# An attention stage written out in a straight line, with single-bank maximum tiles and one burst of value matmuls per position

**Trace summary.** How to read it: one execution, slowest core, us unless ns; L and a number is a source line. 1 busy time by engine, 2 the same in 40 slices (tenths; PEclk the granted TensorE clock), 3 DMA queues, 4 the chain that set the end, 5 groups by cost and what they waited for, 6 DMA issues and landing times. The chain is left out here.

```text
span 1146.9 us, 18863 instructions
## 1 busy us (share of the span) xinstructions
PE 989.0 (86%) x5702; PEld 420.3 (37%) x5702; DVE 860.1 (75%) x1308; ACT 716.3 (62%) x1507; POOL 211.2 (18%) x274
## 2 busy tenths in 40 slices
PE   2559667689999999999999899999999999974990
PEld 2559634112332322233332233232323233433990
DVE  4737679897888888688888788888888885654672
ACT  1147537206777777677777677777777776742870
POOL 2471477400000000000000000000000000117255
PEclk9999878658999999899999999999999999995995
DMA  9935316901201012010110101202111000025444
GB/s 281 218 120 142 101 37 211 278 35 43 44 2 43 22 23 45 2 44 8 36 44 1 45 4 41 44 1 44 26 19 44 1 2 3 1 86 161 148 142 118
DMA packets 96792, 77.80 MB, mean 68 GB/s; under 512 B 14505, under 2 KB 79045, under 8 KB 96709
## 3 DMA queue, kind: packets, MB, share of 16 engines
q1 hardware_dynamic: 92613, 68.32, 22.6%
q0 software_dynamic: 4096, 8.40, 2.4%
HBM read 43.96 MB, written 31.06 MB: 65 GB/s over the span
## 5 line engine op out<-in xcount | busy, mean ns | idle before, releaser
L1093 DVE TENSOR_REDUCE maxima<-turn 128x1 f32<-128x1024 f32 x512 | 603.0, 1220 | 127.6 <-PE turn L1057 127.6
L1225 ACT ACTIVATE shared<-scores 128x512 f32<-128x512 f32 x1004 | 546.7, 595 | 236.6 <-PE scores L1149 235.2
L1149 PE MATMUL scores<-q_stacks,k_stacks 99*128 99x512 bf16 x1004 | 344.8, 385 | 8.8 <-issue 6.1
L1057 PE MATMUL turn<-k_stacks,q_stacks 96*128 96x512 bf16 x1024 | 325.7, 401 | 19.7 <-DMA k_stacks<-k_parts 7.5
L1149 PEld LDWEIGHTS scores<-q_stacks,k_stacks 99*128 99x128 bf16 x1004 | 97.8, 98 | 309.3 <-ACT shared L1225 215.2
L1057 PEld LDWEIGHTS turn<-k_stacks,q_stacks 96*128 96x128 bf16 x1024 | 97.0, 99 | 146.0 <-DVE maxima L1093 40.4
L1162 PE MATMUL av<-shared,v_group 128*32 128x512 f32 x1024 | 138.1, 612 | 0.0
L1162 PE MATMUL av<-shared,rope_tables 128*32 128x512 f32 x1024 | 136.2, 604 | 0.0
L1328 POOL TENSOR_TENSOR maxima_negated<-zeros,maxima 128x32 f32<-128x32 f32 x16 | 4.0, 252 | 541.3 <-DVE maxima L1093 541.3
L384 POOL DMA_INDIRECT attn_tokens<-slots_out,slot_indices x64 | 64.4, 1006 | 74.4 <-DMA slots_out<-scratch 51.4
L267 POOL DMA_INDIRECT slots_in<-attn_tokens,slot_indices x64 | 64.4, 1006 | 63.1 <-DVE slot_indices L338 44.3
(11 more groups left out here) (153 smaller groups left out, 758.6 us busy)
## 6 DMA issues: line engine op xcount, KB each, us to landing
q_stacks<-q_parts SPq DMA_DIRECT2D x16, 576.0 KB
k_stacks<-k_parts SPq DMA_DIRECT2D x48, 192.0 KB
scratch<-slots_in SPq DMA_DIRECT2D x20, 384.0 KB, 3.6
slots_out<-scratch SPq DMA_DIRECT2D x20, 384.0 KB, 2.7
q_parts<-shared SPq DMA_DIRECT2D x18, 256.0 KB, 4.3
q_parts<-attn_tokens SPq DMA_DIRECT2D x18, 256.0 KB, 5.2
slots_in<-zeros SPq DMA_DIRECT2D x2, 1920.0 KB, 13.1
shared<-in_L_ffn_w_dram SPq DMA_DIRECT2D x2, 1792.0 KB, 11.1
```

What stands on the lines that cost most here:

```text
L1057: last = pe.matmul(out[:, c * HALF:(c + 1) * HALF], m.qs[0:SHIFT, uu, h, qt * P:(qt + 1) * P], m.ks[0:SHIFT, uu, h, c * HALF:(c + 1) * HAL ...
L1093: dve.tensor_reduce(m.maxima[:, uu % 2, j:j + 1], src[:, :], AX.X, ALU.max).then_inc(turn_free, 1)
L1149: pe.matmul(bank[:, :], m.ks[0:KROWS, u, h, s * P:(s + 1) * P], m.qs[0:KROWS, u, h, c * HALF:(c + 1) * HALF], start=True, stop=True).then_ ...
L1225: act.activation(m.probs[:, s % 2, h, c * HALF:(c + 1) * HALF], bank[:, :], ACT.Exp, scale=SCALE).then_inc(exp_done, 1)
```

**Timings so far.**

| | before |
|---|---|
| time, median of 3 runs | 1147.54 us (1145.8 to 1149.54) |
| profiled execution | 1149.05 us, span 1146.9 us |
| TensorE matmul busy | 989.0 us, 86% of the span |
| VectorE busy | 860.1 us, 75% |
| ScalarE busy | 716.3 us, 62% |
| TensorE busy from 265 to 960 us | 681.9 of 695 us, granted clock 0.99 |
| VectorE and ScalarE busy from 265 to 960 us | 567.3 us and 520.3 us |
| maxima, VectorE, 128x1024 from PSUM (L1093) | 512 of 1220 ns |
| exps, ScalarE, 128x512 from PSUM (L1225) | 1004 of 595 ns |
| VectorE operation on 128x512 from PSUM (L802, L803) | 683 and 679 ns |

**Task.**

```python
def _L0_attn_ref(x, w_qkv, w_out):       # B, L, D = 4, 1024, 128; H = 16, Dh = 8
    qkv = jnp.einsum('bld,ed->ble', x, w_qkv)
    q, k, v = jnp.split(qkv, 3, axis=-1)
    ...
    q = _rope(q)
    k = _rope(k)
    scores = jnp.einsum('blhd,bmhd->bhlm', q, k) * scale
    attn = jax.nn.softmax(scores, axis=-1)
    out = jnp.einsum('bhlm,bmhd->blhd', attn, v).reshape(B, L, D)
    return jnp.einsum('bld,ed->ble', out, w_out)

x = x + 0.5 * _L0_ffn_ref(_layernorm(x), ...)
x = x + _L0_attn_ref(_layernorm(x), ...)
x = x + 0.5 * _L0_ffn_ref(_layernorm(x), ...)
```

**Change tried.** Each maximum tile is one bank of 512 keys in place of two banks, four of them in rotation; VectorE takes twice as many maxima of half the length and joins the halves of a group with one further operation. The value matmuls of both halves of a position follow one another in one burst at the position's end, behind a wait for all eight exps of the position before. Scores and single maxima alternate in a new order. ScalarE's copy of the sums comes behind all eight exps of a position, no longer between them. The loop over the batch is gone: all 16 groups are written out. The score banks rotate through all 1024 scores in one list.

```diff
@@ -989,14 +989,16 @@
...
+    ITEMS = GH * LT * NC
+    PER_POS = GH * NC
...
-    ROUTES = {(4, 9): [("turn", 0)], (5, 0): [("turn", 1), ("project", 0)], (5, 9): [("turn", 2), ("project", 1)],
-              (6, 0): [("turn", 3), ("project", 2)], (6, 9): [("turn", 4), ("project", 3)],
-              (7, 0): [("turn", 5), ("project", 4)], (7, 9): [("project", 5)], (8, 0): [("sum", None)]}
-    route_bank = [m.mx[1][:, 0:HALF]]
+    ROUTES = {(4, 8): [("turn", 0)], (5, 0): [("turn", 1), ("project", 0)], (5, 8): [("turn", 2), ("project", 1)],
+              (6, 0): [("turn", 3), ("project", 2)], (6, 8): [("turn", 4), ("project", 3)],
+              (7, 0): [("turn", 5), ("project", 4)], (7, 8): [("project", 5)], (8, 0): [("sum", None)]}
+    turn_banks = [m.mx[i // 2][:, i % 2 * HALF:(i % 2 + 1) * HALF] for i in range(4)]
+    route_bank = [turn_banks[2]]
 
     def schedule(has_next, has_second):
 
         out = {p: [] for p in BODY_POS}
         for k, p in enumerate(BODY_POS):
             if k < LATE_POS and has_next:
-                out[p] += [("max", 1, EARLY + 4 * k + j) for j in range(4)]
+                out[p] += [("max", 1, EARLY + PER_POS * k + j) for j in range(PER_POS)]
             elif k >= LATE_POS and has_second:
-                out[p] += [("max", 2, 4 * (k - LATE_POS) + j) for j in range(4)]
+                out[p] += [("max", 2, PER_POS * (k - LATE_POS) + j) for j in range(PER_POS)]
         if has_next:
 
-            out[LATE_POS + 2].insert(2 if has_second else 0, ("shift", 1, 0))
-        out[LT + 1].insert(2 if has_second else 0, ("avt", 0, 0))
+            out[LATE_POS + 2].insert(5 if has_second else 0, ("shift", 1, 0))
+            out[LATE_POS + 2].insert(1 if has_second else 0, ("join", 1, 0))
+        out[LT + 1].insert(3 if has_second else 0, ("avt", 0, 0))
         if has_next and not has_second:
 
-        return [t for t in turns if t[0] != "shift"]
+        return [t for t in turns if t[0] not in ("join", "shift")]
 
     def first_turn(b, u):
 
-        short = EARLY - 2 * NC * (B - 1) if isinstance(b, int) and b == B - 1 and u == NG - 1 else 0
+        short = EARLY - 2 * NC * (B - 1) if b == B - 1 and u == NG - 1 else 0
         return FIRST + BODY * (NG * b + u) - short
 
+    def turn_bank(n):
+
+        return turn_banks[n % 4 if n < first_turn(B - 1, NG - 1) else 0]
+
     def place(b, u, ahead):
 
         return (b + 1, u + ahead - NG) if u + ahead >= NG else (b, u + ahead)
 
 
-    def turn_pe(pe, b, u, n, turn, slot):
+    def turn_pe(pe, b, u, n, turn):
         kind, ahead, j = turn
         bb, uu = place(b, u, ahead)
 
-        if not isinstance(n, int) or n >= 2:
-            pe.wait_ge(turn_free, n - 1)
-        out = m.mx[slot]
+        if n >= 4:
+            pe.wait_ge(turn_free, n - 3)
+        out = turn_bank(n)
         if kind == "max":
-            h, qt = j // LT, j % LT
+            h, qt, c = j // NC // LT, j // NC % LT, j % NC
             if j == 0:
                 pe.wait_ge(m.stack_loaded[uu], 64 * (bb + 1))
-            for c in range(NC):
-                last = pe.matmul(out[:, c * HALF:(c + 1) * HALF], m.qs[0:SHIFT, uu, h, qt * P:(qt + 1) * P],
-                                 m.ks[0:SHIFT, uu, h, c * HALF:(c + 1) * HALF], start=True, stop=True)
-                if c == 0:
-                    yield
+            last = pe.matmul(out, m.qs[0:SHIFT, uu, h, qt * P:(qt + 1) * P],
+                             m.ks[0:SHIFT, uu, h, c * HALF:(c + 1) * HALF], start=True, stop=True)
...
+        if kind == "join":
+
+            dve.wait_ge(turn_free, last_maximum(bb, uu) + 1)
+            dve.tensor_tensor(m.maxima[:, :], m.half_maxima[:, uu % 2, 0, :], m.half_maxima[:, uu % 2, 1, :], ALU.max)\
+                .then_inc(maxima_joined, 1)
+            return
         if kind == "shift":
 
             dve.wait_ge(shift_made, g + 1)
 
-            if not (isinstance(g, int) and g == 0):
+            if g > 0:
                 pb, pu = (bb, uu - 1) if uu else (bb - 1, NG - 1)
                 dve.wait_ge(shift_loaded[pu], SHIFT_LOADED * (pb + 1))
 
             dve.transpose(m.m3T[:, :], m.m3[:, :]).then_inc(shift_turned, 1)
             return
         dve.wait_ge(turn_full, n + 1)
-        src = m.mx[slot]
+        src = turn_bank(n)
         if kind == "max":
-            dve.tensor_reduce(m.maxima[:, uu % 2, j:j + 1], src[:, :], AX.X, ALU.max).then_inc(turn_free, 1)
...
@@ -1115,61 +1128,55 @@
 
 
     UNITS = NG * LT * CH
-    WIDE = CH * (LT * (NG - 1) + WIDE_FROM)
-
-    banks = m.st + [m.mx[0][:, j * HALF:(j + 1) * HALF] for j in range(2)]
-    usual = [i % 3 for i in range(UNITS - 1)] + [1]
-    final = usual[:WIDE] + [(3, 4, 0, 1, 2)[i % 5] for i in range(UNITS - WIDE)]
-
-    def before(order, i):
-
-        for d in range(1, UNITS):
-            if (order[i - d] if i >= d else usual[i - d]) == order[i]:
-                return d
+    WIDE = UNITS * B - CH * (LT - WIDE_FROM)
+
+    banks = m.st + turn_banks[0:2]
+    order = [k % 3 for k in range(WIDE)] + [3, 4]
+    for k in range(WIDE + 2, UNITS * B):
+        order.append(min(range(len(banks)), key=lambda i: max(j for j in range(k) if order[j] == i)))
 
     def score_place(b, u, s, c, h):
 
-        i = CH * (LT * u + s) + GH * c + h
-        order = final if isinstance(b, int) and b == B - 1 else usual
-        fresh = order is final and WIDE <= i < WIDE + 2
-        return i, banks[order[i]], None if fresh else before(order, i)
+        k = CH * (LT * (NG * b + u) + s) + GH * c + h
+        earlier = [j for j in range(max(0, k - 8), k) if order[j] == order[k]]
+        return k, banks[order[k]], earlier[-1] if earlier else None
 
     def scores(pe, b, u, s, c, h):
 
-        i, bank, since = score_place(b, u, s, c, h)
-        k = UNITS * b + i
-        if since is None:
+        k, bank, earlier = score_place(b, u, s, c, h)
+        if WIDE <= k < WIDE + 2:
 
             pe.wait_ge(turn_free, first_turn(B - 1, NG - 1))
-        elif not isinstance(k, int) or k >= 3:
-
-            pe.wait_ge(exp_done, k - since + 1)
+        elif earlier is not None:
+
+            pe.wait_ge(exp_done, earlier + 1)
         if s == 0 and c == 0 and h == 0:
             pe.wait_ge(shift_loaded[u], SHIFT_LOADED * (b + 1))
         pe.matmul(bank[:, :], m.ks[0:KROWS, u, h, s * P:(s + 1) * P], m.qs[0:KROWS, u, h, c * HALF:(c + 1) * HALF],
                   start=True, stop=True).then_inc(score_full, 1)
 
-    def product(pe, b, u, s, c):
+    def product(pe, b, u, s):
 
         g = 4 * b + u
-        if s == 0 and c == 0:
+        if s == 0:
             pe.wait_ge(v_ready, g + 1)
 
             pe.wait_ge(av_kept, g + 1)
-        pe.wait_ge(exp_done, CH * (LT * g + s) + GH * (c + 1))
-        at = VROWS * (1 - c)
-        for h in range(GH):
-            last = pe.matmul(m.av[0][32 * h:32 * h + 32, :], m.vgroup[u % 2][:, s, h, at:at + 32],
-                             m.probs[:, s % 2, h, c * HALF:(c + 1) * HALF], start=(s == 0 and c == 0),
-                             stop=(s == LT - 1 and c == NC - 1))
+        pe.wait_ge(exp_done, CH * (LT * g + s + 1))
+        for c in range(NC):
+            at = VROWS * (1 - c)
+            for h in range(GH):
+                last = pe.matmul(m.av[0][32 * h:32 * h + 32, :], m.vgroup[u % 2][:, s, h, at:at + 32],
+                                 m.probs[:, s % 2, h, c * HALF:(c + 1) * HALF], start=(s == 0 and c == 0),
+                                 stop=(s == LT - 1 and c == NC - 1))
         last.then_inc(pv_done, 1)
 
-    ORDER = "SSVSMSMMMSSVSMSMMM"
-
-    def position_pe(pe, b, u, pos, turns, n, slot, has_next):
-
-        makers = [turn_pe(pe, b, u, n + k, t, (slot + k) % 2) for k, t in enumerate(own_turns(turns))]
-        unit = chunk_products = 0
+    ORDER = "MSMSMSMSMMSSMSMSV"
+
+    def position_pe(pe, b, u, pos, turns, n, has_next):
+
+        turns = own_turns(turns)
+        unit = 0
         for at, what in enumerate(ORDER):
             for part, chunk in ROUTES.get((pos, at), []) if not has_next else []:
                 if part == "turn":
@@ -1180,18 +1187,18 @@
                     rt.sum_choices(pe, 0)
             if what == "V":
                 if pos > 0 and (pos <= LT or has_next):
-                    product(pe, *step_of(b, u, pos - 1), chunk_products)
-                chunk_products += 1
+                    product(pe, *step_of(b, u, pos - 1))
             elif what == "S":
                 if pos < LT or has_next:
                     scores(pe, *step_of(b, u, pos), unit // GH, unit % GH)
                 unit += 1
-            elif makers:
-                if next(makers[0], "end") == "end":
-                    makers.pop(0)
-        for t in makers:
-            for _ in t:
-                pass
+            elif turns:
+                if turns[0][0] == "avt":
+                    turn_pe(pe, b, u, n, turns.pop(0))
+                    n += 1
+                if turns:
+                    turn_pe(pe, b, u, n, turns.pop(0))
```

(96 more changed lines are left out.)

**Predicted.** TensorE was taken to bound the attention stage, VectorE alone the stretch ahead of the scores. Burst -10, straight line -11, copy of the sums +5 and maxima +3 sum to -13, shaded to -11: 1136.5 us, likely between 1122 and 1152.

**Effect.** The kernel now needs 3.7% less time.

| | before | after |
|---|---|---|
| time, median | 1146.67 us (beside these runs) | 1105.17 us (1103.93 to 1106.07) |
| ratio, 95% interval | | 0.9634 (0.9612 to 0.9657) |
| span of the profiled execution | 1146.9 us | 1103.8 us |
| first maximum to first exp | 47.95 us | 47.64 us |
| start of ScalarE's copy of the sums, first to last group | 310.5 to 1020.9 us | 306.8 to 976.6 us |

What follows compares the result with a forecast made beforehand.

Steps and rivals of the forecast that it cites:

- What bounds the stage: Attention stage: TensorE is the bound, half a position taking 2.84 us, 1.00 us of it the burst of eight value matmuls.
- The cost of a burst: Value matmuls in attention: about 0.20 us per burst doesn't scale with the clock; one of sixteen takes about 1.9 us.
- ScalarE's loop: Three score banks in attention: exps 0.545 us apart make a position 5.6 us against 5.68, -10 us, give or take 8.
- The loop over the batch: Loop's end, coming twice: TensorE held 3.09 us, slow clock behind it about as much again; straight line gives -11 us.
- The copy of the sums: ScalarE's copy in each of 16 groups: waits for the burst and delays the next exp 0.3 us, +5 us.
- Maxima ahead of the scores: Before the scores, VectorE sets the pace: two half maxima take 1.20 to 1.28 us against 1.18, +3 us over 40 items.
- The way to slower: Attention: long burst starves ScalarE, score-bank and VectorE queue waits add 0.2 us a position, +25 us, about 1160 us; slower 0.12.

**Why the prediction was wrong.**

The kernel became 41.5 us faster, 1146.7 to 1105.2 us, where 11 us had been forecast. Nearly half of the gain, 19.8 us, is the single burst of value matmuls, 13.7 us is the loop written out, and 7.6 us the new tiles and order. The forecast went wrong in the price of the single burst: it had ScalarE take back more than half of what the fewer turns save.

**What bounds the stage: right.** The prediction took TensorE to be the bound of the attention before, and it was: half a position took 2.84 us with no wait of TensorE in it.

**The cost of a burst: right in kind, a little small.** It was put at 0.20 us each, from two durations, 1.07 us at full clock and 1.94 us at half. It is 0.24: sixteen value matmuls in one burst hold TensorE 1.86 us where two bursts of eight held it 2.00, and the entry, 0.31 us from the last score matmul's start in place of 0.22, is paid once less. (The two starts at half clock, granted clock 0.50, are 1.86 us apart against 1.00 at full clock; 2 x 1.00 - 1.86 is 0.14 us, the same as the fixed part of the burst without its entry.) With two bursts put back into the changed kernel a position went from 5.44 to 5.69 us and the kernel from 1105.2 to 1125.0 us. This is the main cause of the gain. The Trainium skill, "TensorEngine Tiling (Array Packing)", Key Properties, says that a change of tiling mode drains TensorE; the value matmuls use column tiles and their neighbours the whole array. By that rule each burst has a fixed price whatever its length, and the 0.24 us agree. So does the trace at the turns: the weights of the first value matmul, and of the first matmul behind the burst, are loaded only as that matmul starts, while f32 transposes over the whole array get theirs one matmul ahead and start in the usual 0.22 us. No run tells a drain from another fixed cost of the turn.

**ScalarE's loop: the step that failed.** Scores have three banks, and each waits for an exp to give one back. The prediction had this loop set the pace and take back more than half of the gain: exps 0.545 us apart, hence 5.6 us for a position and -10 us in all. That distance was half the duration of a pair of exps, 1.09 us, which counts the end of the second one as if it held up the next. One exp lasts 0.60 us, so the second starts 1.09 - 0.60 = 0.49 us after the first; after the change eight exps take 4.03 us, which is 0.60 + 7 x 0.49. Four distances of 0.49 and the last exp's 0.60 make 2.56 us, not 2.78. With that the loop closes in 5.44 us, at TensorE's own pace, and a position takes 5.44 us: -0.24 us in each of some 126 positions, -30 us where -10 was predicted, of which the position in which a group changes gives a part back (below), so that 19.8 us remained. That this loop is real and as long as that was shown with two bursts of eight placed close together, one maximum matmul between them: it then closes in 5.90 us, sets the pace, and the kernel takes 1148.3 us.

**The loop over the batch: right.** -11 us was predicted, for two jumps of 3.09 us each and the slow clock behind them. With the loop alone written out the kernel took 1132.6 us, 13.7 less; at the two jumps it gained 10.9 us, in one other group 1.6, and the rest in tenths.

**The copy of the sums: wrong, and another cost was missed.** It was to delay the next exps by 0.3 us in each of 16 groups, +5 us. It fits into ScalarE's idle time behind the burst: the first exp starts 0.41 us after its score, as in any position. Instead VectorE is late where a group changes: with 4.88 of 5.44 us taken by maxima, its reciprocals and products keep two maximum matmuls waiting, about 0.5 us a group. That is no loss against the kernel before, which lost as much in the same place (0.9 us extra with the transposes, then and now). It is a gain not made: with two bursts in the changed kernel the extra is only 0.4 us.

**Maxima ahead of the scores: too high.** +3 us was predicted; the stretch from the first maximum to the first exp went from 47.95 to 47.64 us. Half maxima start 0.60 us apart, against 1.18 for a whole one.

**The way to slower: did not happen, but is near.** The prediction feared that the long burst makes ScalarE's three banks and VectorE's queue hold TensorE up. With single-bank tiles neither does within a group. With the wide tiles of two banks kept, the same order with one burst took 1188.3 us: TensorE waits 0.4 and 0.26 us for a tile, a position takes 6.11 us. So the single-bank tiles gain little by themselves, at most 7.6 us with two bursts kept (1132.6 to 1125.0, together with the new order, from which they were not separated), but in this order the single burst needs them.

Step by step the change is: written-out loop -13.7 us, new tiles and order with two bursts -7.6 us, one burst in place of two -19.8 us; in sum -41.1 us of the measured 41.5. Against the loop written out alone, the rest of the change gave -27.4 us (1132.6 to 1105.2), where the forecast had -10 + 5 + 3 = -2. The positions explain it: -30 us in place of -10, and the two costs of 8 us together didn't come. The position in which a group changes has the same extra in both kernels; the new tiles and order take half of it away and the single burst brings it back. The first 2.4 us of the profile's difference lie ahead of all changed code; the first maximum starts between 208.9 and 213.0 us over the profiles of these kernels, for which no cause was looked for.

**What to carry to other kernels.**

Where two kinds of matmul alternate, one in column tiles and one over the whole array, count the entries into the packed kind and gather them, and then ask whether the buffers on both sides last through the longer burst: four banks that come free every 0.60 us did, two that come free every 1.18 us did not, though VectorE's work was nearly the same. Take the rate of an engine from the distance of starts, (duration of a run of n less duration of one) / (n - 1), not from the duration divided by n; over a loop of five operations this was worth 0.2 us of 5.4. Two loops that close in nearly the same time leave no reserve: with the two bursts close together ScalarE's loop grew to 5.90 us, 0.2 us past TensorE's own work, and the kernel took 23 us more than with the two bursts half a position apart.

**What was not expected of the hardware.**

- A burst of column-tiled value matmuls costs about 0.24 us beyond its matmuls: 1.00 us for eight and 1.86 us for sixteen, so 0.86 us for eight more and 0.14 us fixed, and 0.09 us more at the entry.
- A maximum over 512 elements in PSUM starts 0.60 us after the one before (64 of them in 38.35 us), one over 1024 elements 1.18 us (34 in 40.01 us). Where they run back to back, halving the operations cost 2% of VectorE's time, not the 6% that the prediction allowed:

```profile
210.63 38.35 DVE L1105 TENSOR_REDUCE half_maxima<-turn 128x1 f32<-128x512 f32 x64 [2.92 <-PE turn L1064]
```

- The backward jump of a hardware loop cost about 5.5 us each time (10.9 us for two): 3.09 and 3.06 us in which TensorE got nothing, and half the clock after it (granted clock 0.50 from 462 to 466 us behind the first jump and from 655 to 657 us behind the second; 0.99 over the whole stage).
